# Ranking each batch's rows by neighbour count before the gathers of a two-layer graph kernel

## The chip, the core and the metric

One core of a Trainium2 chip runs the whole kernel. Five engines work at once, each in the order of its own program: TensorE (PE, with its weight loads as PEld), VectorE (DVE), ScalarE (ACT), GpSimd (POOL) and SyncE (SP, which only issues DMAs). They wait for each other by semaphores. The metric is the device time of one launch in microseconds.

## The reference

The inputs are `x` of 8 batches x 2048 nodes x 256 features, and `adj`, 8 x 2048 x 2048 integers of 0 or 1 with a share of ones of 0.0078125, so a node has 16 neighbours on average. Cut to what matters:

```
h   = max(layernorm(x), 0)
idx = the first 25 neighbours of each node, lowest column first   # fewer where it has fewer
agg = max over those rows of h          # also over 0 where the node has 25 or fewer
x   = x + relu(concat(h, agg) @ W0 + b0)                 # layer 0, one node at a time
h   = max(layernorm(x), 0) @ W1                          # 4 heads of 64
w   = leaky_relu(e_src[i] + e_dst[j]) where adj[i, j], else -1e9
out = x + layernorm(relu(softmax(w) @ h + bias) + h) * gamma + beta    # per head
```

The rows of layer 0 don't depend on each other, so any order of them gives the same result. Layer 1 of a batch needs every row of layer 0 of that batch.

## The kernel before

The work is cut into 128 tiles of 128 rows (16 per batch) for layer 0, and 128 units (one head of 512 rows, 16 per batch) for the attention of layer 1. All engines run one list of steps, `j` from -1, each cut into 16 slots `s`. In a step every engine does, slot by slot, its share of several tiles and units at different stages. There are 128 tiles and 128 units, one of each per step, so in the middle of the run a step holds one tile of the neighbour search, one of the gathers, one of the dense layer and one unit of attention.

Before the change, in step `j`: the neighbour search of tile `j` on DVE (`first_neighbours`: the groups of eight columns in which the row has neighbours, then the columns), whose last piece writes 25 row numbers, `idx` (L577). POOL, which has a program of its own and no slots, issues 25 indirect DMAs per tile (L523), each of which fetches for the 128 rows of the tile one neighbour's 1 KB row out of `table`, the normalised `x` in DRAM; missing neighbours fetch a row of zeros. The 25 columns lie in three buffers of 8, 8 and 9, `gath`, one set only: a group is fetched again when DVE has reduced the tile before (`red_ok`). In step `j` DVE reduces the groups of tile `j-2` by maximum (`take_max`, L586, two halves of 128 features, in slots 4, 5, 9, 10, 14, 15), and PE, ACT and DVE do the dense part of tile `j-3` (`DENSE` = 4). A row tile's results go to DRAM by SP: `x1_d`, `hp_d` (the 4 heads' values), `src_d` (the source scores), while the destination scores stay in SBUF in `sd`.

The attention of a batch starts when its 16 tiles are dense: `FACTORS` (step 19 of the batch) computes the maxima and exponentials, `VALUES` (step 20) the weighted values of 16 tiles, three DVE instructions of 128x520 each (L689, L693, L696), and `EDGES` (21) is the lag of the units: unit `u` runs in step `u + 21`. In each slot of it ACT computes a sign mask (L1093), DVE combines it with the adjacency mask (L707) and PE multiplies it with the values (L947), with a ring of `D` = 7 buffers between DVE and PE; a second product with the mask alone (L963) follows per slot 8 to 15. The table of `x` is made in quarters of a batch, two per step (`table_quarter`, 512 KB in and 512 KB out), in the first 14 steps.

`whole_run` is timed; if a check at its end fails, a slow direct path computes the second layer again.

Of the kernel before, what the change touches and what calls it, by code (L numbers as in the profile page):

```python
# [29 lines left out]
S = 25  # L30
# [11 lines left out]
GROUPS = (range(0, 8), range(8, 16), range(16, S))  # L42
NR = len(GROUPS)
# [14 lines left out]
STEPS = range(-1, UNITS + EDGES + 2)  # L58

# [37 lines left out]
def graph_layers(nc, x, adj, w0, b0, w1, a_src, a_dst, bias1, gamma1, beta1, c_ident, c_bits, c_base, c_bit, c_ofs, out):  # L97
    with ExitStack() as ctx:
# [27 lines left out]
        table = scratch("table", (B * ROWS, C))  # L126
        maskT_d = scratch("maskT_d", (B, NT, P, NT, P), BF16)
        x1_d = scratch("x1_d", (B, NT, P, C))
        hp_d = scratch("hp_d", (B, NT, P, H * (E + 1)))
        src_d = scratch("src_d", (B, H, N))  # L130
        table_g = table.rearrange("(b r) c -> b r c", b=B)

# [22 lines left out]
        x0 = [sb(f"x0_{i}", [P, Q, C]) for i in range(2)]  # L155
        st0 = sb("st0", [P, Q, 6])
        mv0 = sb("mv0", [P, Q, 2])
        rs0 = [sb(f"rs0_{i}", [P, Q]) for i in range(2)]
        nm0 = [sb(f"nm0_{i}", [P, Q]) for i in range(2)]
# [15 lines left out]
        idx = [sb(f"idx{i}", [P, S], U32) for i in range(3)]  # L175
        gath = [sb(f"gath{g}", [P, len(GROUPS[g]), C]) for g in range(NR)]
        part = sb("part", [P, NR, C])
        hx = [sb(f"hx{i}", [P, 2, C]) for i in range(4)]
        agg = sb("agg", [P, C])
        hT = sb("hT", [P, 4, P])  # L180
        x1 = [hx[i][:, 1, :] for i in range(4)]
# [4 lines left out]
        h1T = sb("h1T", [P, 2, P])  # L186
        hps = [sb(f"hps{i}", [P, H, E + 1]) for i in range(2)]
        sd = sb("sd", [P, NT, 2 * H])
        eT = [sb(f"eT{i}", [H, P]) for i in range(2)]
# [16 lines left out]
        kd = [sb(f"kd{i}", [P, NT, H]) for i in range(2)]  # L206
        asrc, adst, wa_tmp = (flat[:, i * C:(i + 1) * C].rearrange("p (h e) -> p h e", h=H) for i in range(3))
# [7 lines left out]
        hpl = [sb(f"hpl{i}", [P, H, E + 1]) for i in range(4)]  # L215
        f0 = sb("f0", [P, Q, E + 1])
# [5 lines left out]
        outq = x0  # L222
# [21 lines left out]
        hx_in = [sem(f"hx_in{i}") for i in range(4)]  # L244
        mask_ok = sem("mask_ok")
        turn_ok, mT_ok, keys_ok, idx_ok = sem("turn_ok"), sem("mT_ok"), sem("keys_ok"), sem("idx_ok")
        g_in = [sem(f"g_in{s}") for s in range(S)]
# [5 lines left out]
        x1_out = [sem(f"x1_out{i}") for i in range(4)]  # L253
        hp_out = [sem(f"hp_out{i}") for i in range(2)]
        e_out = [sem(f"e_out{i}") for i in range(2)]
        sd_ok = sem("sd_ok")
        dT_ps, dd_ok, db_ps, exp_in, exp_ok = sem("dT_ps"), sem("dd_ok"), sem("db_ps"), sem("exp_in"), sem("exp_ok")
        hpl_in = [sem(f"hpl_in{i}") for i in range(4)]
# [42 lines left out]
        def table_quarter(j, s, offset):  # L301

            g = j * NT + s - offset
            if g < 0:
                c, rest = divmod(g + NT, NT // NQ)
            else:
                c, rest = divmod(g, NT // 2)
                c += NQ
            return c if rest == 0 and 0 <= c < B * NQ else None

        def masked_at(j, s):

            u = unit_at(j - EDGES)
            if u is None or s < NT // 2:
                return None, None
            first = u % (NQ * H) == 0
            if first and s < 12:
                return u, s - 8
            if first:
                return u + 1, s - 12  # L320
            if s < 12 and (u + 1) % (NQ * H):
                return u + 1, s - 8
            return None, None

        def masked_out_at(j, s):

            u = unit_at(j - EDGES)
            if s == 12 and u is not None:
                if u % (NQ * H) == 0:
                    return u  # L330
                if (u + 1) % (NQ * H):
                    return u + 1
            if s == 1 and u is not None and u % (NQ * H) == 1:
                return u
            return None

        def wait_hx(eng, k):

            eng.wait_ge(hx_in[k % 4], (k // 4 + 1) * 32)

        def wait_table(eng, b):

            for stored in x0_out:
                eng.wait_ge(stored, (b + 1) * NQ // 2 * 16)

        def whole_run(block):

            @block.sync
            def _(sp):
# [3 lines left out]
                def load_small():  # L353
                    for dst, src in ((ident[:], c_ident), (base[:], c_base), (bitc[:], c_bit), (ofsc[:], c_ofs),
                                     (bits_w[:], c_bits)):
                        sp.dma_start(dst, src).then_inc(const_in, 16)
# [19 lines left out]
                def load_hx(k):  # L376
                    b, r = divmod(k, NT)
                    if r == 0:
                        wait_table(sp, b)

                    free(sp, x1_out[k % 4], k // 4 * 16)
                    free(sp, h1_ok, k - 3)
                    sp.dma_start(hx[k % 4][:, 0, :], table_g[b, r * P:(r + 1) * P, :]).then_inc(hx_in[k % 4], 16)
                    sp.dma_start(hx[k % 4][:, 1, :], x[b, r * P:(r + 1) * P, :]).then_inc(hx_in[k % 4], 16)
# [5 lines left out]
                def store_x1(k):  # L390
                    sp.wait_ge(x1_ok, k + 1)
                    sp.dma_start(x1_d[k // NT, k % NT], x1[k % 4]).then_inc(x1_out[k % 4], 16)

                def store_projected(k):
                    b, r = divmod(k, NT)
                    sp.wait_ge(hp_ok, 3 * (k + 1))
                    sp.dma_start(hp_d[b, r], hps[k % 2][:].rearrange("p h v -> p (h v)")).then_inc(hp_out[k % 2], 16)
                    sp.dma_start(src_d[b, :, r * P:(r + 1) * P], eT[k % 2][:]).then_inc(e_out[k % 2], 16)

                def load_values(n):  # L400
                    b, t = divmod(n, NT)
# [14 lines left out]
                def load_src(u):  # L416
                    b, q, h = u // (NQ * H), u // H % NQ, u % H
                    if u % (NQ * H) == 0:
                        for stored in e_out:
                            sp.wait_ge(stored, (b + 1) * NT // 2 * 16)  # L420
# [5 lines left out]
                def load_x1(q):  # L426
# [3 lines left out]
                    if r == 0:  # L430
                        for stored in x1_out:
                            sp.wait_ge(stored, (b + 1) * NT // 4 * 16)
# [4 lines left out]
                def load_projected(q):  # L437
                    b, r = divmod(q, NQ)
                    if q == 0:
                        sp.wait_ge(zero_out, 16)  # L440
# [11 lines left out]
                def rows_of(ap, c):  # L452
                    g, q = divmod(c, NQ)
                    return ap[g, q * Q * P:(q + 1) * Q * P, :].rearrange("(t p) c -> p t c", p=P)

                def load_x0(c):

                    free(sp, x0_out[c % 2], c // 2 * 16)
                    sp.dma_start(x0[c % 2][:], rows_of(x, c)).then_inc(x0_in[c % 2], 16)

                def store_table(c):
                    sp.wait_ge(x0_relu, (c + 1) * Q)
                    sp.dma_start(rows_of(table_g, c), x0[c % 2][:]).then_inc(x0_out[c % 2], 16)
# [910 lines left out]
```

## Time and profile before

| | us |
|---|---|
| median of 3 runs | 4787.28 (4785.93 to 4790.61) |
| the profiled execution | 4785.23 |
| its span in the trace | 4781.4 |
| DVE busy | 4126.4 |
| PE busy (PEld 3028.8 beside it) | 3403.7 |
| POOL busy | 3180.3 |
| ACT busy | 2944.0 |

The first ~735 us hold layer 0 alone, up to 4320 us both layers overlap, and the rest is attention, at the end alone. "Busy" leaves out the time in which an engine issues or decodes. For POOL that matters: each of its DMAs shows 0.9 to 1.0 us busy, and a fixed stretch of 0.3 us, put down to "issue", ahead of it.

### The profile page before, as it was taken

What the parts mean: (1) busy time and instruction counts of PE and PEld (TensorE: products, weight loads), DVE (VectorE), ACT (ScalarE), POOL (GpSimd) and SP (SyncE); (2) the same over time, 40 slices, a digit from 0 to 9 for tenths busy, and PEclk for the clock granted to TensorE, in tenths of its full rate; (3) what the DMA queues carried; (4) which work ended last, traced back from release to release, by engine and by line L of the source; (5) the groups of instructions that cost most, each with busy time, mean ns of one, the idle gap of its engine ahead of it and who ended that gap; (6) DMA issues with size and microseconds to landing.
All of it is one profiled execution on the core that took longest, in us unless ns stands there. A gap on an engine that the chain in (4) does not pass through costs nothing. (4 is left out here: it accounts for less than half of the span.)

```text
span 4781.4 us, 142829 instructions
## 1 busy us (share of the span) xinstructions
PE 3403.7 (71%) x56348; PEld 3028.8 (63%) x56348; DVE 4126.4 (86%) x9990; ACT 2944.0 (62%) x7050; POOL 3180.3 (67%) x3204
## 2 busy tenths in 40 slices
PE   0232336888687877888687777877687777788898
PEld 0121226777586766777576766777577766777798
DVE  4776769988999999989998999989998999997666
ACT  3333226666666666666676666666676666665776
POOL 2666777777677776777677776777777776775000
PEclk9655558999799988999799988999799998999899
DMA  5878777787677776787687776777678777775220
GB/s 171 218 214 222 188 194 191 212 211 207 171 202 213 197 209 185 215 210 208 170 211 207 200 203 185 214 208 203 172 210 209 203 206 185 216 200 127 63 80 29
DMA packets 427906, 901.34 MB, mean 189 GB/s; under 512 B 77401, under 2 KB 242914, under 8 KB 427234
## 3 DMA queue, kind: packets, MB, share of 16 engines
q0 software_dynamic: 153600, 419.64, 39.8%
q1 hardware_dynamic: 273634, 472.57, 30.1%
q8 instruction: 444, 7.27, 0.6%
q14 instruction: 228, 1.87, 0.1%
HBM read 757.15 MB, written 134.75 MB: 187 GB/s over the span
## 5 line engine op out<-in xcount | busy, mean ns | idle before, releaser
L523 POOL DMA_INDIRECT gath<-table,idx x3200 | 3180.1, 994 | 1203.4 <-issue 949.7
L1093 ACT ACTIVATE rb<-srcb,kd 128x512 bf16<-128x512 f32 x2048 | 1435.5, 717 | 962.9 <-DVE gt L707 952.9
L947 PE MATMUL acc<-val,gt 128*128 128x130 bf16 x24576 | 1726.7, 230 | 98.4 <-DVE gt L707 85.9
L586 DVE TENSOR_REDUCE part<-gath 128x128 f32<-128x1024 f32 (+1 forms) x768 | 1527.7, 1991 | 262.9 <-DMA gath<-table,idx 253.9
L947 PEld LDWEIGHTS acc<-val,gt 128*128 128x128 bf16 x24576 | 1571.7, 103 | 190.2 <-DVE gt L707 112.3
L707 DVE TENSOR_TENSOR gt<-rb,maskq 128x512 bf16<-128x512 bf16 x2048 | 838.9, 417 | 105.8 <-PE acc L947 51.1
L963 PE MATMUL macc<-val,maskq 128*128 128x65 bf16 x24576 | 858.6, 195 | 45.3 <-issue 40.3
L963 PEld LDWEIGHTS macc<-val,maskq 128*128 128x128 bf16 x24576 | 821.5, 99 | 50.3 <-issue 50.2
L881 PE MATMUL tps<-identb,mask_h 128*128 128x128 bf16 x2048 | 183.7, 241 | 462.9 <-ACT mask_h L1015 462.3
L881 PEld LDWEIGHTS tps<-identb,mask_h 128*128 128x128 bf16 x2048 | 137.0, 108 | 506.5 <-ACT mask_h L1015 492.4
L891 PE MATMUL kps<-w_sb,hT 128*128 128x256 f32 x1024 | 304.2, 449 | 1.2 <-ACT hT L1007 0.7
L1025 ACT ACTIVATE mT<-tps,minus 128x1024 bf16<-128x1024 bf16 x256 | 281.2, 1099 | 34.4 <-PE tps L881 34.2
L919 PE MATMUL cps<-r,h1T 128*128 128x264 f32 x512 | 192.2, 510 | 138.3 <-ACT h1T L1039 137.7
L1015 ACT ACTIVATE mask_h<-adj_h,minus 128x1024 bf16<-128x1024 int32 x256 | 290.4, 1134 | 0.0
L911 PE MATMUL cps<-ident,h 128*128 128x128 f32 x256 | 63.2, 334 | 303.9 <-ACT h L1035 303.8
L1079 ACT CAST val<-flat 128x520 bf16<-128x520 f32 x256 | 156.7, 618 | 199.2 <-DVE flat L693 160.6
L891 PEld LDWEIGHTS kps<-w_sb,hT 128*128 128x128 f32 x1024 | 219.7, 226 | 36.4 <-ACT hT L1007 1.7
L911 PEld LDWEIGHTS cps<-ident,h 128*128 128x128 f32 x256 | 28.3, 155 | 313.9 <-ACT h L1035 313.7
L919 PEld LDWEIGHTS cps<-r,h1T 128*128 128x128 f32 x512 | 109.8, 238 | 181.4 <-ACT h1T L1039 166.4
L552 DVE MAX8 k<-key 128x8 f32<-128x256 f32 x512 | 214.7, 419 | 1.4
L870 PE MATMUL cps<-ident,hx 128*128 128x128 f32 x256 | 60.2, 322 | 182.0 <-DVE agg L595 152.4
L574 DVE MAX8 c<-cand 128x8 f32<-128x200 f32 x512 | 184.4, 360 | 1.1
(132 smaller groups left out, 3695.2 us busy)
## 6 DMA issues: line engine op xcount, KB each, us to landing
adj_h<-adj SPq DMA_DIRECT2D x256, 512.0 KB
maskT_d<-mT SPq DMA_DIRECT2D x128, 512.0 KB
maskq<-maskT_d SPq DMA_DIRECT2D x128, 512.0 KB
gath<-table,idx POOLq DMA_INDIRECT x3200
srcb<-src_d SPq DMA_DIRECT2D x128, 256.0 KB
hp_d<-hps SPq DMA_DIRECT2D x128, 130.0 KB
hpl<-hp_d SPq DMA_DIRECT2D x128, 130.0 KB, 3.9
hq<-hp_d SPq DMA_DIRECT2D x32, 520.0 KB
```

Source lines behind the costliest of these rows:

```text
L523: pool.indirect_dma_start(out=gath[g][:, i, :], out_offset=None, in_=table[0:(b + 1) * ROWS], in_offset=bass.IndirectOffsetOnAxis(ap=idx[k ...
L552: top.done(v.max(eight, key[:]))
L586: v.tensor_reduce(part[:, g, c], gath[g][:, :, c].rearrange("p s c -> p c s"), AX_X, ALU.max)\
L707: v.tensor_tensor(gt[n % D][:].rearrange("p (t r) -> p t r", t=Q), rb[n % DR][:].rearrange("p (t r) -> p t r", t=Q), maskq[q % 2][:, :, jt ...
L881: ins = turn(tps[:, i * P:(i + 1) * P], mask_h[hf][:, i * P:(i + 1) * P], identb[:])
L891: mm(o, hT[:, i, :], w0_sb[:, i, :], start=(i == 0), stop=False)
L919: mm(cps[:, 0:W1N], h1T[:, i, :], r1[:, i, :], start=(i == 0), stop=(i == 1))
L947: ins = mm(o, gt[n % D][:, t * P:(t + 1) * P], val[:, jt * H + h, part, :], start=(jt == 0 and part == 0 and t % 2 == 0), stop=(jt == NT - ...
L963: ins = mm(macc[:, t * w:(t + 1) * w], maskq[q % 2][:, t, jt, :], val[:, jt * H + h, part, E + 1:V], start=(t == 0 and jt == 0 and part == ...
L1015: a.activation(mask_h[hf][:], adj_h[hf][:], ACT.Square, bias=minus1[:, 0:1], scale=4.0, accum_out=chk[k // NT % 2][:, 0, m % (2 * NT):m % ...
L1025: a.activation(mT[k % 2][:, hf * (NT // 2):(hf + 1) * (NT // 2), :].rearrange("p t r -> p (t r)"), tps[:], ACT.Sign, bias=minus1[:, 0:1], ...
L1093: a.activation(rb[n % DR][:], srcb[h % 2][:], ACT.Relu, bias=kd[b % 2][:, jt, h:h + 1], scale=BIG).then_inc(relu_ok, 1)
```

## The change

The rows of a batch are put in order of their neighbour count on the chip, and then cut into tiles. A tile of rank `r` gathers only `SLOTS[r]` columns, 25 to 11, 272 per batch in place of 400; they are taken in the order longest, shortest, second longest, and so on (`ORDER`). For that:

* The neighbour search writes 25 list entries and the row's own number into `stage` (L643, L644). When all 16 tiles of a batch are searched (step 16 of the batch), `row_ranks` on DVE, PE and ACT counts rows per degree and gives each row its rank. POOL scatters the 16 lists of 104 bytes per row to `idxs_d` by rank, and SP loads a ranked tile's list into `sidx` (`load_lists`).
* POOL fetches the tile's own rows, `h` and `x` together (2 KB, `gather_own`; the table now holds both), then the groups, and scatters the finished row tile of three tiles before (2096 bytes per row: `x1`, `hp` and the scores) to `rows_d` by row number (`scatter_row`). SP's loads of `hx` and its stores of `x1`, `hp` and `src` go.
* The scores come back from `rows_d` when all rows of the batch have landed (`load_scores`), into `sd2`; the source scores are turned by PE once per batch instead of two matmuls per tile.
* Since ranks need the whole batch, the gathers lag by `LAG` = 21 tiles; `FACTORS` goes from 19 to 40 and `EDGES` from 21 to 41. The last step is 20 later.
* The table is made in eighths of a batch, still two per step, now in 32 steps (256 KB in, 512 KB out each). `D` goes from 7 to 6, `hx` and `hpl` from 4 buffers to 3, `srcb` is loaded in slot 9 instead of 1, and the products with the mask alone of a batch's first units move by 4 slots. A direct path for layer 0 is added behind the check.

```diff
+SLOTS = (25, 23, 21, 20, 19, 18, 18, 17, 16, 16, 15, 14, 14, 13, 12, 11)
+ORDER = tuple(n // 2 if n % 2 == 0 else len(SLOTS) - 1 - n // 2 for n in range(len(SLOTS)))
-D, DR = 7, 4
+D, DR = 6, 4
-DENSE = 4
-FACTORS, VALUES, EDGES = NT + DENSE - 1, NT + DENSE, NT + DENSE + 1
-VOFF = 5
+LAG = NT + 5
+DENSE = LAG + 2
+FACTORS = VALUES = NT + LAG + 3
+EDGES = FACTORS + 1
+VOFF = 10
...
+                def load_lists(k):
+                    b, n = divmod(k, NT)
+                    if n == 0:
+                        sp.wait_ge(lists_out, (b + 1) * NT * 16)
+                    free(sp, rows_out[k % 2], (k - 4) // 2 * 16)
+                    r = b * N + ORDER[n] * P
+                    sp.dma_start(sidx[k % 6][:], idxs_d[r:r + P]).then_inc(sidx_in[k % 6], 16)
+                def load_scores(b):
+                    wait_rows(sp, b)
+                    sp.dma_start(sd2[:], sd_d[b].rearrange("t p c -> p t c")).then_inc(sd_in, 16)
...
+                        if s == 6 and tile_at(j - LAG + 1) is not None:
+                            load_lists(j - LAG + 1)
+                        b = batch_at(j, FACTORS - 1)
+                        if s == 12 and b is not None:
+                            load_scores(b)
...
-                    pool.wait_ge(idx_ok, k + 1)
+                for k in range(NT):
+                    scatter_lists(0, k)
+                    gather_own(k)
                     for g in range(NR):
-                        free(pool, red_ok, 2 * ((k - 1) * NR + g + 1) if k else 0)
-                        for i, s in enumerate(GROUPS[g]):
-                            pool.indirect_dma_start(
+                        gather_group(k, g)
+                        if g == 1 and k >= 3:
+                            scatter_row(k - 3)
+                    b, i = divmod(k + LAG - NT, NT)
+                    if i < 4 and 0 < b < B:
+                        for n in range(4 * i, 4 * i + 4):
+                            scatter_lists(b, n)
+                for k in range(NB - 3, NB):
+                    scatter_row(k)
...
+                def row_ranks(b, piece):
+                    if piece == 0:
+                        dve.wait_ge(idx_ok, (b + 1) * NT)
+                        link(v.tensor_scalar(degs, stage[b % 2][:, :, 0:S], float(2 * (b * ROWS + N)), None, ALU.is_lt))
+                        link(v.tensor_reduce(rank[:], degs, AX_X, ALU.add))
+                        v.tensor_tensor(onehot[:], over(rank[:], 1, [P, IDW, NT]), over(levels[:], 2, [P, IDW, NT]),
+                                        ALU.is_equal).then_inc(onehot_ok, 1)
...
-                    v.tensor_reduce(part[:, g, c], gath[g][:, :, c].rearrange("p s c -> p c s"), AX_X, ALU.max)\
+                    v.tensor_reduce(part[:, g, c], gath[g][:, 0:n, c].rearrange("p s c -> p c s"), AX_X, ALU.max)\
...
+                        free(dve, rows_out[k % 2], k // 2 * 16)
-                        dve.wait_ge(hp_ok, 3 * (b + 1) * NT)
-                        link(v.tensor_copy(sd2[:], sd[:]))
+                        dve.wait_ge(sd_in, (b + 1) * 16)
...
-                    for i in range(2):
-                        ins = mm(cps[0:H, 3 * P:4 * P], r1[:, i, C:C + H], h1T[:, i, :], start=(i == 0), stop=(i == 1))
```

Where the instructions stand. POOL's program of before, in the middle of the run, is one tile after another: three groups of 8, 8 and 9 gathers, the first of which waits for the list of its own tile.

```order
L523 DMA gath<-table,idx 128x256 [waits red_ok,idx_ok]
L523 DMA gath<-table,idx 128x256 x7
L523 DMA gath<-table,idx 128x256 [waits red_ok]
L523 DMA gath<-table,idx 128x256 x7
L523 DMA gath<-table,idx 128x256 [waits red_ok]
L523 DMA gath<-table,idx 128x256 x8
```

Now, at the start of the second batch's long tile (25) and the short one (11) behind it (L558 is the fetch of own rows, L552 the scatter of finished rows):

```order
L558 DMA hx<-table,sidx 128x512 [waits sidx_in4,x1_ok,x0_out1,x0_out0]
L567 DMA gath<-table,sidx 128x256 [waits red_ok]
L567 DMA gath<-table,sidx 128x256 x7
L567 DMA gath<-table,sidx 128x256 [waits red_ok]
L567 DMA gath<-table,sidx 128x256 x7
L552 DMA rows_d<-row,sidx 2049x524 [waits hp_ok]
L567 DMA gath<-table,sidx 128x256 [waits red_ok]
L567 DMA gath<-table,sidx 128x256 x8
L558 DMA hx<-table,sidx 128x512 [waits x1_ok,sidx_in5]
L567 DMA gath<-table,sidx 128x256 [waits red_ok]
L567 DMA gath<-table,sidx 128x256 x2
```

A tile has two DMAs more than its columns, and the scatter stands between the second and the third group, behind a wait for ACT (`hp_ok`).

DVE before, where a batch's factors begin (L649, in slot 3 of the step, behind three rounds of the search of another tile):

```order
L550 MATCH_REPLACE key<-k,key 128x256 [waits dve_c]
L649 COPY sd<-sd 128x128 [waits hp_ok]
L651 TENSOR_SCALAR kd<-sd 128x64 [waits dve_c]
L652 TENSOR_SCALAR negd<-sd 128x64
L653 TENSOR_REDUCE dmm<-sd 128x4 [waits dve_c]
```

And now (L744, in slot 0, behind the first two pieces of a search):

```order
L851 RECIPROCAL var<-var 128x4 [waits root2_ok,dve_c]
L606 TENSOR_TENSOR key<-key,kps 128x256 [waits dve_c]
L744 COPY scol<-sd 128x64 [waits dT_ps,sd_in,bytes_ok]
L745 TENSOR_SCALAR kd<-sd 128x64
L746 TENSOR_SCALAR negd<-sd 128x64
L747 TENSOR_REDUCE dmm<-sd 128x4 [waits dve_c]
L748 TENSOR_REDUCE dmm<-negd 128x4
L801 TENSOR_TENSOR gt<-rb,maskq 128x512 [waits gt_used,relu_ok]
```

The wait is now for a DMA (`sd_in`) that SP issues when the scatters of all 16 tiles have landed, and it stands ahead of the step's search, masks and reductions.

## Rows read from the trace of the kernel before

**Rows 1.** The page: span, and busy time of each engine

```profile
span 4781.4 us, 142829 instructions
...
PE 3403.7 (71%) x56348; PEld 3028.8 (63%) x56348; DVE 4126.4 (86%) x9990; ACT 2944.0 (62%) x7050; POOL 3180.3 (67%) x3204
```

**Rows 2.** Stages in windows (us): window, its length, then as the head row says

```profile
core 0: us, PE busy (x) PEld busy (x) DVE busy (x) ACT busy (x) POOL busy (x), PEclk, DMA share, GB/s
65.90:91.90 26.00, 2.67 (x32) 2.05 (x32) 15.37 (x60) 9.30 (x18) 19.77 (x21) 1.00 0.76 234
100.00:700.00 600.00, 186.21 (x979) 121.45 (x979) 418.78 (x1016) 180.39 (x388) 413.39 (x433) 0.60 0.76 204
2450.90:2480.10 29.20, 24.16 (x444) 21.73 (x441) 28.96 (x71) 21.28 (x53) 22.23 (x23) 1.00 0.71 204
2388.80:2928.50 539.70, 415.84 (x7001) 372.30 (x6998) 500.61 (x1196) 363.10 (x885) 400.34 (x401) 0.92 0.76 200
4449.50:4781.40 331.90, 294.25 (x6268) 288.80 (x6268) 221.13 (x609) 224.48 (x495) 0.00 (x0) 0.91 0.20 59
```

**Rows 3.** DVE's last piece of a search: how often, duration, first and last start

```profile
L577 DVE TENSOR_SCALAR idx<-c x128: 160/176/379, 64.5 to 4320.0; 128x25 uint32<-128x25 f32 x128
```

**Rows 4.** ACT's sign masks, the first work of a unit, the same

```profile
L1093 ACT ACTIVATE rb<-srcb,kd x2048: 704/722/726, 734.8 to 4757.8; 128x512 bf16<-128x512 f32 x187
```

**Rows 5.** Groups by line, 2388 to 2928: busy, mean ns | idle before, releasers

```profile
L523 POOL DMA_INDIRECT gath<-table,idx x401 | 401.3, 1001 | 139.7 <-issue 119.5 <-DVE part L586 19.9 <-DVE idx L577 0.3
```

**Rows 6.** The same with layer 0 alone, 100 to 600 us

```profile
L523 POOL DMA_INDIRECT gath<-table,idx x353 | 337.8, 957 | 165.5 <-issue 102.1 <-DVE part L586 63.4
```

**Rows 7.** DVE's reductions by form, over the span

```profile
L586 DVE TENSOR_REDUCE part<-gath 128x128 f32<-128x1024 f32 x512 | 984.8, 1924 | 5.8 <-issue 5.3
...
L586 DVE TENSOR_REDUCE part<-gath 128x128 f32<-128x1152 f32 x256 | 542.9, 2126 | 257.1 <-DMA gath<-table,idx 253.9 <-issue 3.2
```

**Rows 8.** What DVE waited for: us in total, times, longest us

```profile
DVE part L586 <- DMA gath<-table,idx: 253.9, 72, 12.7
DVE st L626 <- DMA x<-x: 151.6, 30, 16.0
DVE gt L707 <- PE acc L947: 51.1, 36, 2.5
```

**Rows 9.** Groups by line over the span: score matmuls, values, table, weights

```profile
L921 PE MATMUL cps<-h1T,r 128*4 128x128 f32 x512 | 95.5, 320 | 0.0
...
L689 DVE TENSOR_TENSOR flat<-hpl,eBB 128x520 f32<-128x520 f32 x128 | 88.7, 693 | 2.9 <-DMA hpl<-hp_d 2.8
L693 DVE TENSOR_TENSOR flat<-flat,val 128x520 f32<-128x520 f32 x128 | 88.7, 693 | 0.0
L696 DVE TENSOR_TENSOR val<-flat,val 128x520 bf16<-128x520 f32 x128 | 88.6, 692 | 1.5 <-ACT val L1079 1.2
...
L626 DVE BATCH_NORM_STATS2 st<-x 128x6 f32<-128x256 f32 x128 | 45.0, 414 | 151.7 <-DMA x<-x 151.6
...
L802 DVE TENSOR_TENSOR flat<-r,flat 128x256 f32<-128x256 f32 x4 | 1.7, 420 | 0.1
L803 DVE TENSOR_REDUCE r<-flat 128x4 f32<-128x256 f32 x4 | 1.7, 420 | 0.1
```

**Rows 10.** DMA issues: queue, count, KB each, median us to landing

```profile
hpl<-hp_d SPq DMA_DIRECT2D x128, 130.0 KB, 3.9
...
x<-x SPq DMA_DIRECT2D x32, 512.0 KB, 5.7
table<-x SPq DMA_DIRECT2D x32, 512.0 KB, 3.9
```

**Rows 11.** DVE in order of time, first steps: start, us, [idle before, releaser]

```profile
74.27 1.41 DVE L626 BATCH_NORM_STATS2 st<-x 128x6 f32<-128x256 f32 x4 [6.44 <-DMA x<-x]
...
109.76 1.41 DVE L626 BATCH_NORM_STATS2 st<-x 128x6 f32<-128x256 f32 x4 [16.03 <-DMA x<-x]
```

More of the change, by code:

```diff
@@ L52, with group_size, gathered @@
 UNITS = B * NQ * H
-D, DR = 7, 4
+D, DR = 6, 4
+NX = N // (2 * P) * B
 AHEAD, BEHIND = 3, 2
-DENSE = 4
-FACTORS, VALUES, EDGES = NT + DENSE - 1, NT + DENSE, NT + DENSE + 1
-VOFF = 5
+LAG = NT + 5
[3 more added lines that the diff above has]
+VOFF = 10
 STEPS = range(-1, UNITS + EDGES + 2)
+def group_size(k, g):
+    return (SLOTS[ORDER[k % NT]] + g) // NR
+def gathered(k, g):
+    return sum(group_size(i, g) for i in range(k + 1))
 class Chain:
@@ L174, in graph_layers @@
         c32 = sb("c32", [P, 32])
-        idx = [sb(f"idx{i}", [P, S], U32) for i in range(3)]
-        gath = [sb(f"gath{g}", [P, len(GROUPS[g]), C]) for g in range(NR)]
+        stage = [sb(f"stage{i}", [P, NT, IDW], U32) for i in range(2)]
+        sidx = [sb(f"sidx{i}", [P, IDW], U32) for i in range(6)]
+        own = sb("own", [P, 1])
+        levels = sb("levels", [P, IDW])
+        room = sb("room", [P, IDW])
+        below = sb("below", [P, P], BF16)
+        onesb = sb("onesb", [P, P], BF16)
+        onehot = sb("onehot", [P, IDW, NT], BF16)
+        rank = sb("rank", [P, NT])
+        ranku = [sb(f"ranku{i}", [P, NT], U32) for i in range(2)]
+        gath = [sb(f"gath{g}", [P, GATH[g], C]) for g in range(NR)]
         part = sb("part", [P, NR, C])
-        hx = [sb(f"hx{i}", [P, 2, C]) for i in range(4)]
-        agg = sb("agg", [P, C])
+        hx = [sb(f"hx{i}", [P, 2, C]) for i in range(3)]
+        row = [sb(f"row{i}", [P, ROWW]) for i in range(2)]
+        agg = part[:, NR - 1, :]
         hT = sb("hT", [P, 4, P])
-        x1 = [hx[i][:, 1, :] for i in range(4)]
+        x1 = [row[i][:, 0:C] for i in range(2)]
+        hps = [row[i][:, HP:SD].rearrange("p (h v) -> p h v", h=H) for i in range(2)]
         st1 = sb("st1", [P, 6])
@@ L185, in graph_layers @@
         h1 = sb("h1", [P, C])
[L186 to L189, printed above, removed]
+        h1T = hT[:, 0:2, :]
+        eT = sb("eT", [H * NT, P])
         sd2 = sb("sd2", [P, NT, 2 * H])
@@ new lines, in gather_group, with gathered_before @@
+                def gather_group(k, g):
+                    free(pool, red_ok, 2 * ((k - 1) * NR + g + 1) if k else 0)
+                    first = gathered_before(k, g)
+                    for i in range(group_size(k, g)):
+                        pool.indirect_dma_start(out=gath[g][:, i, :], out_offset=None, in_=table_h[0:2 * (k // NT + 1) * ROWS],
+                                                in_offset=at(sidx[k % 6][:, first + i:first + i + 1])).then_inc(g_in[g], 16)
+                def gathered_before(k, g):
+                    return sum(group_size(k, i) for i in range(g))
@@ L629, in norm_quarter @@
                         free(dve, x0_norm, c)
[L630 removed]
+                        for t in range(2):
                             ins = v.bn_aggr(mv0[:, t, :], st0[:, t, :])
@@ L1351, in constants @@
         "c_ofs": b.astype(np.int32),
+        "c_own": i[:, None].astype(np.float32),
+        "c_levels": np.broadcast_to((S - np.arange(IDW)).astype(np.float32), (P, IDW)).copy(),
+        "c_room": np.broadcast_to(np.array([P * sum(n >= S - c for n in SLOTS) for c in range(IDW)], np.float32), (P, IDW)).copy(),
+        "c_below": (i[:, None] < i[None, :]).astype(mybir.dt.np(BF16)),
     }
```

473 lines of the change are left out of this document (306 added, 167 removed).

## The prediction

> **What bounds the kernel now.** I read the page first, then windows of its stages, then POOL's and DVE's groups, then DVE's waits; the chain of waits says nothing here, since it stops at the last few instructions.
>
> The page alone misleads: DVE is busy 86% of the span and POOL 67% [rows 1]. Cut into stages it reads otherwise. In one batch of the overlapped part, 539.7 us for 16 steps, DVE is busy 500.6 us and POOL 400.3 [rows 2]; but POOL's 401 DMAs there have 119.5 us of "issue" between them, a fixed stretch that it can't skip [rows 5]. So one indirect DMA costs (401.3 + 119.5) / 401 = 1.30 us, and 400 per batch 520 us. Both engines are thus nearly full, and POOL sets the pace: a tile of 25 needs 32.5 us of POOL, while a step in which POOL has a lead lasts 29.2 us, of which DVE works 29.0 [rows 2]. Of DVE's waits over the run the longest in total is that for gathered columns, 253.9 us [rows 8]. PE needs 24.2 us of such a step at full clock, ACT 21.3: neither is next to bind.
>
> Ahead of it, until unit 0 starts at 735 us [rows 4], POOL alone binds: 25 DMAs at (337.8 + 102.1) / 353 = 1.25 us, plus 63.4 us of waits for DVE's reductions [rows 6]. The end, 331.9 us from the last add of the 110th unit on, holds attention alone and no gather [rows 2].
>
> **What the change removes.** Per tile 8 of 25 columns on average (272 in place of 400 per batch).
> On POOL: 17 gathers + own rows + scattered rows + one list = 20 DMAs, 320 per batch x 1.30 = 416 us instead of 520. A scatter and a 2 KB row don't occur in the trace. I give them the gather's 1.30, the nearest row; the ends are 1.25 [rows 6] and twice 1.30, since a row is twice as long.
> On DVE: a half reduction takes 1924 ns for 8 columns and 2126 for 9 [rows 7], so a column costs 202 ns and the rest, 0.3 us, stays with each of the six. 8 columns x 2 halves x 0.202 = 3.2 us per tile. If time went with columns throughout it would be 3.85 (1924 / 8 = 240 each); the lower end I take at 2.1, two thirds, as two shapes are little to draw a line through.
> The Trainium skill ("VectorE: DVE Perf Modes", section "The perf-mode tier table") knows only the one-element-per-cycle mode for this reduction, and its "Specifications" give 0.96 GHz: by an estimate from that page a column of 128 costs 133 ns, the tile saves 2.1 us and the sum comes out 96 us higher. The trace doesn't agree: its added column costs 202 ns [rows 7].
> On PE the score matmuls go, 95.5 / 128 = 0.75 us a tile [rows 9], beside other work. Nothing comes of it, as PE isn't late.
>
> **What it adds.** On DVE one small instruction per tile (0.2 us), and about ten for the ranks per batch, of up to 416 elements: between 0.42 us (256 elements) and 0.69 (520) each [rows 9], 5 us a batch. A wait: L744 in slot 0 of step 40 of each batch now waits for the scores to come back from DRAM. Behind it stand the whole step's search, masks and reductions, and PE waits for the masks. The last row tile is scattered by POOL after the second group of the tile three further on, which can't start before DVE reduced that group's forerunner in slot 10 of the step before: 8 gathers (10.4 us, to the end of that step), the scatter (1.3), its landing and SP's load of the scores (3.9 each by the table store and the value load [rows 10]). That is 9 us if POOL is on time. I take 12; ends 4 and 30 (POOL's two groups wholly late).
> POOL's load is uneven, and its buffers are single. Tiles 12 to 15 of a batch also carry the lists; from there to the third tile of the next batch are 173 DMAs or 225 us, against 8 DVE steps of 26.2 = 210. I take 8 us of the 15 as waits.
> SP's later load of `srcb` (slot 9) has four slots, 6.5 us, against 3.9 to 5.7 us for nearby transfers [rows 10], and signs run three slots ahead: nothing, at worst 1 us a step.
> And 20 more steps.
>
> **The sum, by stages of the new kernel.**
> (a) Search alone, to step 20. No gather runs until the first batch is searched and ranked. Step 1 of before shows such a step nearly bare: 26.0 us, DVE busy 15.4 [rows 2]. Off it come eight weight instructions (8 x 0.42 = 3.4) and four of eight statistics (1.7) [rows 9], and a little for loads half as big: 20 us. Ends 10.3 (no wait for `x`) and 30 (one wait of 16 us per step, as at 109.8 [rows 11]; the mean is 151.6 / 30 = 5 [rows 8]). The first search ended at 64.5 [rows 3]; with two table pieces less ahead of it about 45. 19.75 steps x 20, weights and the list's load (7): the first gather at 447.
> (b) Dense layer and gathers, to step 41: tile 0 needs 26 x 1.25 = 33, landing and reductions 9: 489. Tiles 1 to 18 have 358 DMAs x 1.25 = 447. Waits 45, out of 64 at the rate of [rows 6], as the loads of `x` end half way. 980 us.
> (c) Both, 87.4 steps to the last search. DVE per batch: 500.6 - 16 x (3.2 - 0.2) + 5 = 458; at 29.0 of 29.2 busy 462; the scores' wait 12, POOL's lateness 8: 482, above POOL's 416. 87.4 / 16 x 482 = 2633, and 33 more, since six batch starts of some 61 us (values 3 x 0.69 x 16 = 33 [rows 9], factors, ranks, waits) lie in it rather than 5.46. 2666 us.
> (d) 22 steps without search: DVE needs under 20 us, POOL 432 DMAs x 1.30 = 562, waits 20: 582.
> (e) 2.4 steps of attention alone at 18 us, 43, then the same end as before, 332.
> 980 + 2666 + 582 + 43 + 332 = 4603 us of span. The profiled execution took 3.8 us more than its span, and the median 2 us more than that execution: about 4610 us, 3.7% below 4787.
>
> So of the 104 us that POOL loses per batch, or 830 in all, less than a quarter comes out. DVE is late next, 58 us below the old pace, and the list of a whole batch costs some 245 us ahead of the attention (980 against 735).
>
> **Rivals.**
> *Scores come late.* If POOL is behind by its two groups whenever a batch ends, DVE stands 30 us instead of 12 at L744. Eight times 18 is 144: 4754 us. For it: the scatter stands behind the groups of a long tile (23), just after the tiles with lists. Against: a DVE that stands lets POOL catch up, and then those groups cost no wait.
> *The new DMAs are dear* (the other side). If scatter, list and own rows take 2.6 us each instead of 1.3, POOL needs 48 x 1.3 = 62 us more per batch, 478, as much as DVE; I take 20 us of collisions a batch, 110, and 114 such DMAs in the two stages where POOL sets the time cost 148: 4870 us, slower than now. It decides from about 2.2 us each (114 x 0.9 = 103, and some 75 from the overlap). For it: twice the bytes per row, and writing to DRAM. Against: POOL's 0.95 to 1.0 us doesn't follow landing, since its DMAs run on while it goes on to the next.
> *Everything hides.* Batches at 462 us, and 15 us instead of 20 in stage (a): 109 and 99 less, 4400 us; half of it 4500. For it: the plain step shows DVE at 99%. Against: a batch of now has 39 us in which DVE does nothing [rows 2].
> *Columns are cheaper than their slope*, saving 2.1 us: 87.4 x 1.1 = 96 more, 4705 us. Only two shapes speak against it.
> *The lists don't fit and the slow path runs.* In the drawn inputs the row that opens each ranked tile has no more neighbours (25 at most counted) than its tile has slots, in all batches, so I give it 1%.
>
> **How the numbers follow.** Forecast 50% (its own range 4510 to 4700), scores late 15%, dear DMAs 10%, all hidden 19%, cheap columns 5%, slow path 1%. What this kernel's measurement can tell from no change is 0.2%, about 10 us. Faster: nearly all of the first, two thirds of the second, all of the fourth and fifth, 0.83. Slower: most of the dear DMAs, a third of the late scores and the rest of the first, 0.14. The same: 0.03. The range 4430 to 4820 leaves out the lower half of "all hidden" and the dear DMAs.
>
> **What would show it.** Right: gathers begin near 450 us, unit 0 near 980; in the overlapped part a batch takes 470 to 495 us with DVE busy some 455; POOL's indirect DMAs keep 1.25 to 1.3 us, the scatters too; DVE waits 9 to 15 us at L744 eight times. Wrong: a batch at 510 or more, which L744's wait or PE would have to explain; scatters over 2 us; a plain overlapped step above 27 us with DVE not full (then PE or ACT binds, which I count as hidden); searches of 25 us and more per step at the start.

## The result, and the profile after

The changed kernel takes 4555.95 us (median of four runs, 4552.22 to 4570.72), the kernel before on the same chip 4788.94. The ratio is 0.9526, with a 95% interval of 0.9513 to 0.9539 (the two medians alone give 0.9513). The forecast was 4610 us, 54 us more, and its own range 4510 to 4700.

The page, beside [rows 1]: DVE has 377 us less to do and POOL 600, but the span is only 227 us shorter.

```profile
span 4554.6 us, 139632 instructions
...
PE 3223.6 (71%) x55988; PEld 2949.1 (65%) x55988; DVE 3749.7 (82%) x10303; ACT 2929.1 (64%) x6970; POOL 2580.5 (57%) x2564
```

The stages in windows, in the columns of [rows 2]. The first five are the stages of the forecast, (a), (b), (c), (d) with (e), and the end; then one batch of the overlapped part, one plain step, and one step of search alone.

```profile
0.00:378.00 378.00, 58.85 (x698) 45.39 (x698) 224.75 (x925) 158.08 (x299) 15.76 (x20) 1.00 0.56 185
378.00:912.00 534.00, 190.86 (x1042) 130.05 (x1042) 381.63 (x1040) 173.82 (x354) 374.97 (x392) 0.62 0.65 202
912.00:3580.00 2668.00, 2148.99 (x38289) 1990.91 (x38290) 2441.98 (x6654) 1951.03 (x4729) 1769.67 (x1737) 0.91 0.60 187
3580.00:4212.00 632.00, 531.38 (x9683) 494.96 (x9681) 476.61 (x1069) 417.69 (x1088) 420.14 (x416) 0.94 0.48 144
4212.00:4554.60 342.60, 293.50 (x6284) 287.84 (x6281) 224.69 (x618) 228.51 (x501) 0.00 (x0) 0.91 0.20 59
1383.10:1871.70 488.60, 392.17 (x6998) 363.35 (x6998) 446.98 (x1223) 358.10 (x872) 325.97 (x320) 0.91 0.61 188
1551.00:1576.40 25.40, 23.52 (x448) 21.71 (x445) 25.16 (x72) 21.13 (x56) 18.64 (x20) 1.00 0.77 247
61.50:78.30 16.80, 2.67 (x32) 2.05 (x32) 10.39 (x45) 7.33 (x14) 0.00 (x0) 1.00 0.47 162
```

A batch of 16 steps went from 539.7 us [rows 2] to 488.6, and a plain step from 29.2 to 25.4. DVE is busy 25.16 us of that step: the work that had to hide behind POOL now sets the pace itself.

What DVE waits for, over the run (us in total, times, longest us), beside [rows 8]:

```profile
DVE st L720 <- DMA outq<-x: 175.7, 62, 11.2
DVE gt L801 <- PE acc L1071: 161.6, 141, 3.7
DVE scol L744 <- DMA sd<-rows_d: 96.2, 7, 19.3
DVE part L679 <- DMA gath<-table,sidx: 87.9, 31, 8.2
DVE gt L801 <- ACT rb L1227: 62.0, 57, 8.5
DVE row L696 <- DMA rows_d<-row,sidx: 48.0, 20, 8.4
```

And a row of the kernel before that [rows 8] don't have, its wait for ACT's sign mask:

```profile
DVE gt L707 <- ACT rb L1093: 48.4, 68, 2.1
```

The wait for gathered columns fell from 253.9 to 87.9 us, of which 11.5 lie in stage (c) and the rest in (b) and (d). Two waits are new: for the scores (L744), and at L696, where DVE writes a finished row. Two others grew: that for PE from 51.1 us to 161.6, and that for ACT's sign mask, which was 48.4 us in waits of at most 2.1, to 62.0 with some of up to 8.5.

L696 waits for its buffer: there are two `row` buffers, and one is free when the row scatter of two tiles before has landed. Its other DMA, the fetch of the tile's own rows, is long in by then (for the tile below, the 46th, POOL issued it at 1685.14). In order of time, the scatter of the tile two before, and L696:

```profile
1728.86 1.00 POOL L552 DMA_INDIRECT rows_d<-row,sidx  x1 [0.30 <-issue]
...
1732.96 0.42 DVE L696 SCALAR_TENSOR_TENSOR row<-kps,hx 128x256 f32<-128x256 f32 x1 [1.86 <-DMA rows_d<-row,sidx]
```

POOL's DMAs by line (busy, mean ns | idle before), beside [rows 5, 6]:

```profile
L567 POOL DMA_INDIRECT gath<-table,sidx x2176 | 2186.7, 1005 | 1104.8 <-issue 622.2 <-DVE part L679 482.6
L552 POOL DMA_INDIRECT rows_d<-row,sidx x128 | 132.2, 1033 | 66.8 <-issue 37.5 <-ACT row L1172 29.3
L558 POOL DMA_INDIRECT hx<-table,sidx x128 | 131.1, 1024 | 82.8 <-DMA sidx<-idxs_d 44.1 <-issue 38.7
L546 POOL DMA_INDIRECT idxs_d<-stage,ranku x128 | 130.4, 1019 | 352.9 <-DVE ranku L662 314.2 <-issue 38.7
```

A scatter of rows of 2096 bytes, a scatter of 104-byte lists and a gather of 2 KB rows cost POOL the same 1.0 us (and 0.3 of issue) as a gather of 1 KB rows.

DVE's reductions by form, beside [rows 7]:

```profile
...
L679 DVE TENSOR_REDUCE part<-gath 128x128 f32<-128x512 f32 x144 | 149.3, 1038 | 1.0 <-DMA gath<-table,sidx 1.0
...
L679 DVE TENSOR_REDUCE part<-gath 128x128 f32<-128x1152 f32 x16 | 33.8, 2122 | 14.7 <-DMA gath<-table,sidx 14.7
L679 DVE TENSOR_REDUCE part<-gath 128x128 f32<-128x384 f32 x16 | 9.4, 586 | 0.0
```

From 4 to 9 columns one column costs (2122 - 1038) / 5 = 217 ns. All seven forms together take 1074.2 us, 8.39 per tile, against (984.8 + 542.9) / 128 = 11.94 before: 3.5 us a tile saved.

### The profile page after: what moved, and what is told of

Same layout as the page of the kernel before. It is cut to its first block and busy times, and to the rows that moved or that the text cites. A ratio compares the mean times of both kernels' runs of the same rounds, so it can differ in the third digit from the quotient of the medians.

```text
span 4554.6 us, 139632 instructions
## 1 busy us (share of the span) xinstructions
PE 3223.6 (71%) x55988; PEld 2949.1 (65%) x55988; DVE 3749.7 (82%) x10303; ACT 2929.1 (64%) x6970; POOL 2580.5 (57%) x2564
## 3 DMA queue, kind: packets, MB, share of 16 engines
q1 hardware_dynamic: 236082, 424.25, 29.2%
## 5 line engine op out<-in xcount | busy, mean ns | idle before, releaser
L567 POOL DMA_INDIRECT gath<-table,sidx x2176 | 2186.7, 1005 | 1104.8 <-issue 622.2
L1071 PE MATMUL acc<-val,gt 128*128 128x130 bf16 x24576 | 1673.7, 226 | 76.8 <-DVE gt L801 61.1
L1071 PEld LDWEIGHTS acc<-val,gt 128*128 128x128 bf16 x24576 | 1531.1, 100 | 150.4 <-DVE gt L801 78.1
L679 DVE TENSOR_REDUCE part<-gath 128x128 f32<-128x768 f32 (+6 forms) x768 | 1074.2, 1401 | 87.9 <-DMA gath<-table,sidx 87.9
L801 DVE TENSOR_TENSOR gt<-rb,maskq 128x512 bf16<-128x512 bf16 x2048 | 839.8, 418 | 230.3 <-PE acc L1071 161.6
L1087 PE MATMUL macc<-val,maskq 128*128 128x65 bf16 x24576 | 855.2, 195 | 67.6 <-issue 51.1
L980 PE MATMUL tps<-identb,mask_h 128*128 128x128 bf16 x2048 | 197.2, 253 | 468.7 <-ACT mask_h L1143 468.6
L546 POOL DMA_INDIRECT idxs_d<-stage,ranku x128 | 130.4, 1019 | 352.9 <-DVE ranku L662 314.2
L1023 PE MATMUL cps<-r,hT 128*128 128x264 f32 x512 | 177.5, 477 | 184.2 <-ACT hT L1167 184.2
L1023 PEld LDWEIGHTS cps<-r,hT 128*128 128x128 f32 x512 | 102.4, 222 | 222.1 <-ACT hT L1167 209.4
L1186 ACT ACTIVATE rs<-rs,epsc 128x2 f32<-128x2 f32 x64 | 18.9, 296 | 277.6 <-DVE rs L728 277.6
L720 DVE BATCH_NORM_STATS2 st<-outq 128x6 f32<-128x256 f32 x128 | 48.3, 418 | 175.7 <-DMA outq<-x 175.7
```

The costliest lines, as they stand in the source:

```text
L567: pool.indirect_dma_start(out=gath[g][:, i, :], out_offset=None, in_=table_h[0:2 * (k // NT + 1) * ROWS], in_offset=at(sidx[k % 6][:, firs ...
L679: v.tensor_reduce(part[:, g, c], gath[g][:, 0:n, c].rearrange("p s c -> p c s"), AX_X, ALU.max)\
L801: v.tensor_tensor(gt[n % D][:].rearrange("p (t r) -> p t r", t=Q), rb[n % DR][:].rearrange("p (t r) -> p t r", t=Q), maskq[q % 2][:, :, jt ...
L980: ins = turn(tps[:, i * P:(i + 1) * P], mask_h[hf][:, i * P:(i + 1) * P], identb[:])
L1023: ins = mm(cps[:, 0:W1N], h1T[:, i, :], r1[:, i, :], start=(i == 0), stop=(i == 1))
L1071: ins = mm(o, gt[n % D][:, t * P:(t + 1) * P], val[:, jt * H + h, part, :], start=(jt == 0 and part == 0 and t % 2 == 0), stop=(jt == NT - ...
```

## The experiments

The theory after the result: in the overlapped part DVE's work sets the pace, POOL has slack on average, and DVE stands still mainly where it waits for a transfer that POOL or SP issues late (scores, `srcb`). Against it stood three others: that POOL still binds, that the new DMAs are dear, and that another engine stands so close behind DVE that a removed wait comes back as a wait for it. The kernel before took 4776 to 4784 us on the chips of these runs.

**1. The row scatter ahead of the groups.** In POOL's loop the finished rows of tile `k-3` go out before the groups of tile `k`, not after the second.

```
  gather_own(k)
+ if k >= 3: scatter_row(k - 3)
  for g in range(NR):
      gather_group(k, g)
-     if g == 1 and k >= 3: scatter_row(k - 3)
```

> The scatter of the row tile three tiles back is issued right behind the fetch of own rows, ahead of the tile's first group of gathers, instead of behind the second group. Nothing else changes. Theory A (DVE sets the pace of the overlapped part, and its wait for the scores at L744, 96 us in 7 batches, is time lost there): that wait falls below 15 us in all, the wait for rows_d at L696 (48 us) shrinks too, and the time is 4465 us (4440 to 4490). Rival B (POOL is late at the end of a batch, the wait only stands in for waits on the next tile's groups): DVE waits at L679 grow by as much, 4540 us (4525 to 4560).

Measured 4445.48 us (4437.56 to 4456.62), ratio 0.9287 [0.9269, 0.9306]. DVE's waits in it:

```profile
DVE part L679 <- DMA gath<-table,sidx: 121.0, 37, 9.2
...
DVE scol L744 <- DMA sd<-rows_d: 2.5, 3, 1.5
```

The wait for the scores falls from 96.2 to 2.5 us, the one for the row buffer at L696 from 48.0 to nothing, and of the 142 us 110 stay as gain, as theory A had it; 33 come back as waits for gathers. The same batch in windows (its last step first, then all 16) is 476.0 us with DVE's busy time unchanged:

```profile
1805.50:1840.10 34.60, 20.89 (x277) 18.38 (x273) 33.33 (x96) 26.88 (x64) 26.52 (x26) 0.86 0.63 189
1364.10:1840.10 476.00, 393.52 (x6998) 364.07 (x6998) 446.97 (x1222) 357.99 (x873) 323.98 (x320) 0.91 0.62 193
```

In the changed kernel that last step is 47.8 us (its window below), 13 more. So the scores' wait was real time, with POOL's order as its cause.

**2. Half the columns reduced.** DVE reduces only the first half of each group's columns; the output leaves out the others. All DMAs stay.

```
- gath[g][:, 0:n, c]
+ gath[g][:, 0:n // 2, c]
```

> The maxima are taken over the first half of each group's columns only (the other half is left out of the result); all gathers stay. DVE has about 3.5 us less per tile. Theory A (DVE sets the pace of the overlapped part): a batch there falls from 489 us to what POOL needs, 414 us plus 20 to 30 of waits, so 5.5 batches give 250 us back: 4310 us (4270 to 4360). Rival C (PE with a ring of six mask buffers and ACT set it, DVE is only busy): a batch stays above 475 us, 4480 us or more.

Measured 4391.51 us, one run. Its page and DVE's waits:

```profile
PE 3187.0 (73%) x55988; PEld 2929.0 (67%) x55988; DVE 3122.2 (71%) x10303; ACT 2901.0 (66%) x6970; POOL 2544.9 (58%) x2564
```
```profile
DVE gt L801 <- PE acc L1071: 411.6, 303, 5.6
...
DVE part L679 <- DMA gath<-table,sidx: 165.2, 57, 9.5
DVE row L696 <- DMA rows_d<-row,sidx: 117.9, 31, 8.4
```

Neither expectation was met. DVE has 627 us less work, and the time falls by 164: DVE did set the pace, but what it gives up is soon taken by waits for PE (161.6 to 411.6 us), row buffers and gathers. One of its plain steps is 23.7 us, with PE busy for 23.3 of them:

```profile
1457.60:1481.30 23.70, 23.29 (x450) 21.85 (x447) 20.52 (x71) 20.79 (x53) 17.91 (x20) 1.00 0.62 194
```

PE thus stands some 2 us per step behind DVE (25.4 - 23.7), and no saving on DVE alone is worth more than that in a plain step.

**3. The ranking without fewer columns.** All tiles gather 25 columns again, with everything else of the change.

```
- SLOTS = (25, 23, 21, 20, 19, 18, 18, 17, 16, 16, 15, 14, 14, 13, 12, 11)
+ SLOTS = (25,) * 16
```

> All tiles have 25 slots: the ranking, the lag, the fetch of own rows and the scatters stay, but no column is saved. Theory A (POOL pays about 1.3 us for each DMA of any kind, 28 per tile): the gathers, 3584 DMAs x 1.295 and 130 us of waits, run from 379 to 5150 us, then 400 us of the end: 5550 us (5450 to 5650). Rival D (the new DMAs run beside the gathers and cost nearly nothing; only the longer start counts): 4787 + 245 = 5030 us.

Measured 5567.41 us, one run. POOL's line for gathers (busy, mean ns | idle before):

```profile
L567 POOL DMA_INDIRECT gath<-table,sidx x3200 | 3159.2, 987 | 1144.6 <-issue 957.5 <-DVE part L679 187.1
```

With 448 DMAs a batch at 1.3 us POOL binds again, as theory A had it. The 1024 gathers more are (3159.2 + 957.5) / 3200 = 1.29 us of POOL each, 1317 in all; 1011 us of them show in the time, and some 300 went into slack that POOL had. And the change's own parts (lists, own rows, scatters, the lag) cost 5567 - 4784 = 783 us while POOL is the bound.

**4. Fewer columns without the ranking.** The kernel before with 17 columns per tile; the output leaves out columns 18 to 25 of the neighbour lists.

```
- GROUPS = (range(0, 8), range(8, 16), range(16, S))
+ GROUPS = (range(0, 5), range(5, 11), range(11, 17))
```

> The kernel before with 17 of the 25 columns gathered and reduced for every row (the maximum leaves out the last 8): the saving of columns without ranks, lag, scatters and own rows. Theory A: start 555 us instead of 735, batches of 465 us (DVE 445 busy) in 107.4 steps, the same end of 451: 4130 us (4050 to 4200), so that the ranking itself would cost some 430 us of the changed kernel's 4556. Rival C (PE or ACT set the pace of an overlapped step once POOL has slack): 4300 us or more.

Measured 4085.49 us, one run, inside theory A's range. Its sign masks (how often, duration, first and last start) stand for when the units begin:

```profile
L1093 ACT ACTIVATE rb<-srcb,kd x2048: 704/717/726, 608.4 to 4058.0; 128x512 bf16<-128x512 f32 x187
```

Eight columns less are thus worth some 700 us, and the ranking takes 470 of them back: 299 us because unit 0 starts at 907.6 instead of 608.4, the other 171 in the overlap and its end. Theory A's parts were off both ways: the start 53 us later than its 555, and a batch some 456 us in place of 465 (from one start of L649 to the next).

**5. The source rows ahead of the list.** SP is in order. In the changed kernel `load_lists` stands in slot 6 and `load_src` in slot 9; here `load_src` goes to slot 3, but for a batch's first unit.

```
- if s == 9 and unit_at(j - EDGES + 1) is not None:
+ u = unit_at(j - EDGES + 1)
+ if u is not None and s == (3 if u % (NQ * H) else 9):
```

The reason is in the trace of the changed kernel. SP in order of time (start, length, line, transfer), around the step in which the first list of the next batch is loaded:

```profile
1723.20 0.33 SPq L407 DMA_DIRECT2D adj_h<-adj  x1
1743.99 0.33 SPq L417 DMA_DIRECT2D sidx<-idxs_d  x1
1744.37 0.43 SPq L407 DMA_DIRECT2D adj_h<-adj  x1
1744.84 0.43 SPq L450 DMA_DIRECT2D srcb<-src_d  x1
```

SP stands for 20 us until the batch's 16 lists are out, since POOL issues the last of them at 1741.8. The `srcb` row behind it is issued at 1744.8, and ACT, then DVE, wait for it. ACT's row in order of time, and DVE's:

```profile
1751.54 0.72 ACT L1227 ACTIVATE rb<-srcb,kd 128x512 bf16<-128x512 f32 x1 [9.89 <-DMA srcb<-src_d]
```
```profile
1752.35 0.43 DVE L801 TENSOR_TENSOR gt<-rb,maskq 128x512 bf16<-128x512 bf16 x1 [7.38 <-ACT rb L1227]
```

> The changed kernel, but SP's load_src goes to slot 3 of the step instead of slot 9, except for the first unit of a batch, which still waits for its scores; it so stands ahead of load_lists in SP's order. In the trace of the changed kernel ScalarE waits 62.1 us in 6 waits for srcb, the matrix masks follow it, and VectorE loses 8 to 10 us in one step of each batch; two more such steps go to the list load alone. Theory A, the step lost per batch is SP standing in load_lists with the source row behind it: that wait goes from the ACT rows, a batch takes 479 us instead of 488, total 4490 (4470 to 4515). Rival B, the list scatters themselves are what is late and the gathers would be late by as much behind them: the wait moves to L679 on VectorE and the total stays above 4535.

Measured 4539.21 us (4530.53 to 4545.03), ratio 0.9487 [0.9469, 0.9504]: 17 us less, not 66. By its number this is rival B, and the gathers' wait does come up: in stage (c) from 11.5 us to 36.8. The windows show how: that step, the three behind it, and the batch's last, in the changed kernel; then that step and the three behind it here (the last one is 47.4 us).

```profile
1713.90:1751.50 37.60, 25.11 (x466) 23.14 (x462) 28.94 (x75) 21.11 (x53) 28.76 (x30) 0.94 0.48 135
1751.50:1832.00 80.50, 69.38 (x1253) 64.14 (x1254) 74.45 (x210) 63.22 (x156) 59.80 (x61) 0.94 0.71 230
1832.00:1879.80 47.80, 22.01 (x280) 19.46 (x277) 33.64 (x96) 27.01 (x63) 25.64 (x26) 0.76 0.47 137
```
```profile
1716.00:1743.00 27.00, 24.16 (x464) 22.48 (x462) 25.58 (x72) 20.97 (x54) 20.60 (x22) 1.00 0.45 135
1743.00:1832.30 89.30, 73.66 (x1286) 67.78 (x1287) 77.47 (x214) 63.10 (x157) 67.77 (x69) 0.94 0.71 223
```

The step is 10.6 us shorter, and the three behind it 8.8 us longer. DVE's waits there:

```profile
DVE part L680 <- DMA gath<-table,sidx: 10.0, 2, 5.8
```

The gathers were late in the changed kernel as well: POOL's tiles with four lists take 28 to 33 us, DVE's steps 25. While DVE stood for `srcb`, POOL caught up, and its lateness showed nowhere.

**6. Both edits.** The row scatter first, and `load_src` in slot 3.

> Row scatter put ahead of the groups (as in the run before) and load_src in slot 3. Theory A, the two waits stand at different places of a batch and their costs add: 4445 less 50 to 60, so 4390 (4370 to 4420). Rival B, VectorE's and TensorE's remaining slack is small (a step of 25.4 us with 23.5 us of TensorE), so what one wait gives up the next takes: 4425 to 4450.

Measured 4437.36 us (4427.94 to 4442.81), ratio 0.9277 [0.9261, 0.9292]: 8 us less than with the scatter alone, on another chip, and the intervals of the two ratios overlap: a gain is not shown. The time lies in rival B's range, but what takes the gain is not PE. The gathers' wait is now the longest of DVE's, 185.2 us over the run against 121.0, and 56.5 against 8.3 in the overlapped stage. In one batch of 474.9 us:

```profile
DVE part L680 <- DMA gath<-table,sidx: 12.9, 3, 7.8
DVE gt L802 <- PE acc L1072: 7.9, 7, 1.8
```

**7. The lists in two tiles of eight.** As 6, and

```
- if i < 4 and 0 < b < B:
-     for n in range(4 * i, 4 * i + 4):
+ if i < 2 and 0 < b < B:
+     for n in range(8 * i, 8 * i + 8):
```

> As the kernel with both edits, and GpSimd scatters a batch's 16 lists in two tiles of 8 instead of four of 4, so that they are all out two steps earlier at the same lag. Theory A, SP's wait in load_lists had the list scatters as its only cause and nothing else waited for SP there once load_src stood ahead of it: within 10 us of the kernel with both edits. Rival B, eight extra DMAs (11 us at 1.3 us each) in one tile, on 20 us of gathers and 1.3 of a row, make GpSimd late for two tiles, and VectorE waits more at L679: 30 to 60 us above it.

Measured 4440.7 us (4429.61 to 4445.34), ratio 0.929 [0.9274, 0.9305], the same as 6, as theory A had it. Whether these tiles carry four lists each or the first two carry eight does not matter.

**8. Two steps less lag.** As 7, with `LAG = NT + 3`.

> As the kernel with the lists in two tiles, and the lag between a tile's mask and its gathers is two steps shorter (19 steps instead of 21), so the program has two steps fewer. Theory A, the two steps are two of stage (b), in which GpSimd's 20 to 23 us a tile set the pace: no gain there, since the first gather also comes two search steps earlier, but the units start the same number of tiles behind; the first gather comes 2 x 17 us earlier and the end with it: 34 us less than the kernel with the lists in two tiles. Rival B, GpSimd's lists are then late and the gathers of the first tile of each batch wait for SP's lists: 6 x 10 us or more are lost and the total is not below it.

Measured 4417.25 us (4411.53 to 4419.05), ratio 0.9235 [0.9222, 0.9248]: 23 us less than 7, where 34 were expected. The first gather starts 30 us earlier (345.6 against 375.5), and the batches are 3 us longer. Rival B's loss of 60 us or more is not there.

**9. Short tiles where the lists are.** As 6, with another order of the ranks in a batch: 14, 14, 13 and 11 columns in positions 11 to 14, which carry the lists, and the long tiles in 3 to 6. The work is the same.

```
- ORDER = tuple(n // 2 if n % 2 == 0 else len(SLOTS) - 1 - n // 2 for n in range(len(SLOTS)))
+ ORDER = (8, 10, 6, 3, 0, 1, 2, 4, 5, 7, 9, 11, 12, 13, 15, 14)
```

> As the kernel with both edits (row scatter first, load_src in slot 3), and ORDER is another: the tiles in positions 11 to 14 of a batch, which carry four lists each, are now the short ones (14, 14, 13 and 11 columns, 52 in all, where they had 15, 18, 16, 17, in all 66), and the long ones (25, 23, 21, 20) stand in positions 4, 5, 6 and 3, where the batch's longest steps are. The work is the same. Theory A, GpSimd is late in the tiles with lists and that is what the gather waits of L679 are (185 us, 10 to 13 us in the three steps behind the lists of each batch): GpSimd needs 14 x 1.3 = 18 us less there, the waits go, a batch takes 465 instead of 474, 7 x 9 = 60 less, 4375 (4360 to 4395). Rival B, TensorE stands just behind VectorE and takes the place of the gathers, as with the halved reductions: 4415 to 4440. Rival C, the long tiles in a row make the same waits elsewhere: no gain, 4425 or more.

Measured 4354.43 us (4353.48 to 4361.07), ratio 0.9121 [0.9108, 0.9133]: 83 us below 6, or some 75 by the two ratios, since the chips differ; either is more than theory A's 60. A batch is 13.2 us shorter, about the 12.9 us of the waits for gathers, where 9 had been counted. The same steps as in 5 (that step, the three behind, the batch's last), then the whole batch:

```profile
1670.10:1693.50 23.40, 22.36 (x430) 20.93 (x428) 23.16 (x72) 20.95 (x54) 17.92 (x19) 1.00 0.54 148
1693.50:1767.00 73.50, 70.48 (x1343) 65.80 (x1341) 72.16 (x214) 62.63 (x157) 52.42 (x54) 1.00 0.77 243
1767.00:1801.40 34.40, 20.98 (x248) 18.43 (x248) 32.69 (x96) 27.01 (x63) 23.83 (x23) 0.82 0.59 177
1339.70:1801.40 461.70, 388.19 (x6998) 360.64 (x6998) 446.48 (x1222) 357.82 (x872) 324.24 (x320) 0.93 0.64 199
```

What DVE waits for in that batch (two rows of 2.2 and 0.5 us for ACT are left out):

```profile
DVE gt L802 <- PE acc L1072: 7.7, 7, 1.8
```

No wait for a gather, a score or a source row is left in it, and none for a gather in the whole overlapped stage (56.5 us in 6); the 103.8 us that remain over the run lie in the stages before and behind. The batch is DVE's 446.5 us of work and 15 us beside it. This is the fastest of all kernels run here that do the whole work, 4.3% below the changed kernel by their ratios to the kernel before (0.9121 / 0.9526).

**10. The same order with less lag.** The order of 9 on the kernel of 8.

> The same order on the kernel with the lists in two tiles of eight and two steps less lag; the two tiles with lists are now those of 13 and 11 columns. Theory A: as the order is worth 60 us above and 20 us came from the lag, 4355 (4340 to 4375). Rival B: eight lists in one tile (11 us) are more than the short tile gives back (11 columns less than the mean, 6 x 1.3 = 8 us): 4390 to 4415.

Measured 4359.64 us (4353.39 to 4363.84), ratio 0.9129 [0.9116, 0.9141], inside theory A's range and not to be told from 9. The first gather is 34 us earlier, but a batch takes 466 to 470 us against 461 to 462, and in the overlapped stage 28.2 us of waits for gathers are back: as rival B said, eight lists are more than a short tile gives back.

## Why the prediction was right

**The bound.** It said that POOL sets the pace before, and DVE after, 58 us a batch below. The first is argued from [rows 5]: 401.3 + 119.5 = 520.8 us of the 539.7 are POOL's busy time and issue. Experiment 3 fits it, but with 28 DMAs a tile and not 25. Experiments 2 and 9 show the second; a batch came out 51 us below. Wrong beside it: PE and ACT, of which the prediction says "neither is next to bind". PE is only some 2 us per step behind DVE (experiment 2). Its 24.2 us were held against a step of 29.2, not against the 26.2 to come. It costs something already: DVE waits 9.2 us for PE in the batch below, and 1.9 in the batch of [rows 2].

**The stages, forecast and measured.** (a) 447 and 378; (b) 533 and 534; (c) 2666 and 2668; (d) with (e1) 625 and 632; end 332 and 343. The sum is 4603 and 4555.

**(a) was mis-sized**, by more than the whole error. A step of search alone took 16.8 us, not 20. DVE's work in it was right (15.4 - 3.4 - 1.7 = 10.3, measured 10.39). The step of before in [rows 2] held 10.6 us without work, 8.9 of them waits for `x`, and the prediction took off "a little for loads half as big". Measured are 16.8 - 10.4 = 6.4 us without work, of them 2 x 2.8 for `x` (175.7 us in 62 waits, two pieces a step). The 3.2 us too much per step are 63 of the 69 over 19.75 steps.

**(c) is right to 2 us by luck: errors cancel.** DVE's work per batch was 447 and not 458, partly as the reductions save 3.5 us a tile instead of 3.2. Its idle time was 42 us and not 24. A batch so took 488.6 us, 7 more than the forecast's 482, or 36 over 5.46 batches. The 33 us added for a sixth batch start make up for that, and they aren't there: L744 runs five times in the stage, and 5.46 x 488.6 is 2668.

The idle time had been put at 12 us for scores, 8 for gathers and 4 beside. Measured in a batch (1391.2 to 1879.8), the longest waits:

```profile
DVE scol L744 <- DMA sd<-rows_d: 12.9, 1, 12.9
DVE gt L801 <- PE acc L1071: 9.2, 8, 1.8
DVE gt L801 <- ACT rb L1227: 7.4, 1, 7.4
```

The scores came out as forecast (12.2 us a time in stage (c), 96.2 us in 7 waits over the run; experiment 1 gives 13 us for that step). POOL's lateness of 8 us was there, but hidden behind a wait that had been dismissed: the gathers have 1.2 us in this batch, and 10.0 in the same place in experiment 5.

**The step that failed** is the term for `srcb` in slot 9, "nothing, at worst 1 us a step". The four slots were counted from its issue, as if SP were free in slot 9. SP is in order, and in one step of each batch it stands for the lists, so ACT waits 10 us for the row and DVE 7.4 for ACT. For L744 the prediction had asked what its transfer stands behind on POOL; for SP it did not ask. It cost the total little (17 us in experiment 5), since POOL's lateness lay beneath it. PE's 9.2 us a batch had been put at nothing as well. L696's wait for its buffer (48.0 us) was not foreseen either; experiment 1 removes it.

**The rivals.** Dear DMAs: refuted, 1.02 to 1.03 us busy for all three kinds. Scores late: the wait was the forecast's 12, not 30; DVE standing does let POOL catch up, as its counter-argument said, and experiment 5 shows the same once more. Everything hides: not in this kernel, but with other orders of the same work it nearly comes true; 9 has batches of 461.7 us against the 462 named there. That the two agree is partly luck, since the 462 counted 458 us of DVE's work and 9 has 446.5. Cheap columns: refuted by the slope of 217 ns. In the Trainium skill, "VectorE: DVE Perf Modes", section "The perf-mode tier table", only the one-element-per-cycle mode is given for this reduction, 133 ns a column by an estimate; this trace disagrees, with 217 ns a column from 4 to 9 columns, as the two lengths of before did. The slow path did not run: no instruction of it is in the trace.

**What is open.** The 299 us by which the units start later than in experiment 4 were not attacked but for two steps of lag. What the row order of a batch could give beyond 9 was not tried either; by its window some 15 us a batch are left beside DVE's work, half of them waits for PE.

## What to carry to other kernels

When the bound moves to a second engine, list every transfer that the second engine waits for, those that free its buffers too, and for each the queue that issues it and what stands ahead of it there, waits included. A wait that disappears may only have covered another: price an edit after it, not by the wait's length. And where a helper engine's load is uneven, moving short pieces to where extra work stands can be worth as much as removing work (75 to 83 us here, at the same instruction counts).

## Not expected of the hardware

* An indirect DMA costs POOL 1.0 us and 0.3 of issue whether it gathers or scatters, and for rows of 104, 1024, 2048 and 2096 bytes alike.
* The reduction over a strided view takes 586 ns for 3 columns of 128 and 1038 for 4: a step of 452 ns, where each further column costs 217.
